# Token embedding: three fp32r products of split operands replaced by one plain fp32 product in blocks of 64 channels

## The edit

The weights and the input stay plain fp32, and the three products become one. The 192 output channels stand in three blocks of 64: block A holds channels 0 to 63, block B channels 64 to 95 and then 160 to 191, and block C channels 96 to 159. Two groups are handled together. For each of them block A is written to partitions 0 to 63 of a PSUM bank and block B to partitions 64 to 127 of the same bank; block C of the first group and block C of the second share a third bank in the same way. The bias becomes a row of the weights against a row of ones in the padding of x. The input comes in whole groups into four slots, and a slot is loaded again when the pair that used it has ended. The loops over groups are written out instead of being loops of the engines. The diff, without its empty lines and the first lines of the file:

```diff
@@ -119,52 +108,43 @@
     def embed(self):
         nc, inp, hT = self.nc, self.inp, self.hT
         x_d = inp["x"][:, :, 0:N * PATCH]
-        HB = GB // 2
+        SLOTS = 4
+        KB = CH + 1
         with ExitStack() as ctx:
             sb = lambda name, shape, dt=F32: ctx.enter_context(nc.sbuf_tensor(name, shape, dt))
             sem = lambda name: self.semaphore(ctx, name)
             w_nat = sb("tok_w", [96, 2, CH * PATCH])
-            wT_high, wT_low = sb("tok_wT_high", [96, PATCH, C], F32R), sb("tok_wT_low", [96, PATCH, C], F32R)
-            bias = sb("tok_bias", [128, 2])
-            xs = [sb(f"x_half{a}", [96, HB, N * PATCH]) for a in range(2)]
-            high = [sb(f"x_high{i}", [96, GB, N * PATCH], F32R) for i in range(2)]
-            low = [sb(f"x_low{i}", [96, GB, N * PATCH], F32R) for i in range(2)]
+            wT = sb("tok_wT", [96, PATCH, 3, 64])
+            xs = [sb(f"x_group{s}", [96, GB, N * PATCH]) for s in range(SLOTS)]
             psT = [ctx.enter_context(nc.psum_tensor(f"tok_psT{i}", [128, 512], F32)) for i in range(2)]
-            psY = [[ctx.enter_context(nc.psum_tensor(f"tok_y{i}{k}", [128, 512], F32)) for k in range(2)]
-                   for i in range(2)]
+            psAB = [[ctx.enter_context(nc.psum_tensor(f"tok_ab{i}{j}", [128, 512], F32)) for j in range(2)] for i in range(2)]
+            psC = [ctx.enter_context(nc.psum_tensor(f"tok_c{i}", [128, 512], F32)) for i in range(2)]
             w_in, b_in = sem("tok_w_in"), sem("tok_b_in")
-            x_in = [sem(f"x_in{a}") for a in range(2)]
-            turned, wT_high_made, wT_made = sem("tok_turned"), sem("tok_wT_high_made"), sem("tok_wT_made")
-            wT_padded = sem("tok_wT_padded")
-            padded, const_made = sem("tok_padded"), sem("const_made")
-            high_made = [sem(f"x_high_made{i}") for i in range(2)]
-            low_made = [sem(f"x_low_made{i}") for i in range(2)]
-            split_done = [sem(f"x_split{a}") for a in range(2)]
-            y_done = [sem(f"y_done{i}") for i in range(2)]
-            y_kept_act = [sem(f"y_kept_act{i}") for i in range(2)]
-            y_kept_dve = [sem(f"y_kept_dve{i}") for i in range(2)]
+            x_in = [sem(f"x_in{s}") for s in range(SLOTS)]
+            turned, wT_made = sem("tok_turned"), sem("tok_wT_made")
+            wT_padded, x_padded, const_made = sem("tok_wT_padded"), sem("x_padded"), sem("const_made")
+            y_done, y_kept_act, y_kept_dve = sem("y_done"), sem("y_kept_act"), sem("y_kept_dve")
             block = ctx.enter_context(nc.Block())
-            half = lambda a: slice(HB * a, HB * a + HB)
             @block.sync
             def _(sp):
                 sp.dma_start(w_nat[:, :, :], inp["L0_tok_W"].rearrange("(h e) f -> e h f", h=2)).then_inc(w_in, 16)
-                sp.dma_start(bias[0:CA, 0:1], inp["L0_tok_b"][0:CA].rearrange("(e a) -> e a", a=1)).then_inc(b_in, 16)
-                sp.dma_start(bias[0:CB, 1:2], inp["L0_tok_b"][CA:C].rearrange("(e a) -> e a", a=1)).then_inc(b_in, 16)
-                for a in range(2):
-                    sp.wait_ge(padded, a + 1)
-                    sp.dma_start(xs[a][0:CH, :, :], x_d[HB * a:HB * a + HB].rearrange("b c t -> c b t")).then_inc(x_in[a], 16)
-                with sp.Fori(0, G - 1) as g:
-                    for a in range(2):
-                        sp.wait_ge(split_done[a], g + 1)
-                        sp.dma_start(xs[a][0:CH, :, :], x_d[bass.ds((g + 1) * GB + HB * a, HB)].rearrange("b c t -> c b t"))\
-                          .then_inc(x_in[a], 16)
+                for g in range(G):
+                    if g < SLOTS:
+                        sp.wait_ge(x_padded, g + 1)
+                    else:
+                        sp.wait_ge(y_done, (g - SLOTS) // 2 + 1)
+                    sp.dma_start(xs[g % SLOTS][0:CH, :, :], x_d[GB * g:GB * g + GB].rearrange("b c t -> c b t"))\
+                      .then_inc(x_in[g % SLOTS], 16)
+                    if g == 0:
+                        sp.wait_ge(wT_padded, 1)
+                        for at, e in ((0, 0), (64, 64), (96, 160), (128, 96)):
+                            n = 64 if at in (0, 128) else 32
+                            sp.dma_start(wT[CH:KB, 0, :, :].rearrange("a c e -> a (c e)")[:, at:at + n],
+                                         inp["L0_tok_b"][e:e + n].rearrange("(a e) -> a e", a=1)).then_inc(b_in, 16)
             @block.gpsimd
             def _(pool):
@@ -183,96 +163,63 @@
                         mm = pe.transpose(psT[k % 2][0:CH, 96 * j:96 * j + 96], src, self.ident[0:96, 0:96])
                     mm.then_inc(turned, 1)
                 pe.wait_ge(wT_made, PATCH // 2)
-                for s in range(2):
-                    pe.sem_inc(y_done[s], 1)
-                with pe.Fori(0, G // 2) as i:
-                    for s in range(2):
-                        pe.wait_ge(low_made[s], i * 2 + 2)
-                        pe.wait_ge(y_kept_act[s], i + 1)
-                        pe.wait_ge(y_kept_dve[s], i + 1)
-                        parts = ((wT_high, low[s]), (wT_low, high[s]), (wT_high, high[s]))
-                        for n, (w, x) in enumerate(parts):
-                            for k in range(2):
-                                cols, rows = seg(k)
-                                for p in range(PATCH):
-                                    mm = pe.matmul(psY[s][k][0:rows, 0:GT], w[:, p, cols], x[:, :, p:N * PATCH:PATCH],
-                                                   start=(n == 0 and p == 0), stop=(n == 2 and p == PATCH - 1))
-                        mm.then_inc(y_done[s], 1)
-            def over_groups(eng, split, keep):
-                split(0, 0)
-                with eng.Fori(0, G // 2 - 1) as i:
-                    split(i, 1)
-                    keep(i, 0)
-                    split(i + 1, 0)
-                    keep(i, 1)
-                split(G // 2 - 1, 1)
-                keep(G // 2 - 1, 0)
-                keep(G // 2 - 1, 1)
-            two_weights = lambda w, k: w[0:CH, 2 * k:2 * k + 2, :].rearrange("c p e -> c (p e)")
+                pe.wait_ge(b_in, 64)
+                for i in range(G // 2):
+                    s = i % 2
+                    pe.wait_ge(x_in[2 * i % SLOTS], 16 * (2 * i // SLOTS) + 16)
+                    pe.wait_ge(x_in[(2 * i + 1) % SLOTS], 16 * (2 * i // SLOTS) + 16)
+                    if i >= 2:
+                        pe.wait_ge(y_kept_act, i - 1)
+                        pe.wait_ge(y_kept_dve, i - 1)
+                    for p in range(PATCH):
+                        x = [xs[(2 * i + j) % SLOTS][0:KB, :, p:N * PATCH:PATCH] for j in range(2)]
+                        flags = dict(start=(p == 0), stop=(p == PATCH - 1))
+                        for j in range(2):
+                            pe.matmul(psAB[s][j][0:64, 0:GT], wT[0:KB, p, 0, :], x[j], **flags)
+                            pe.matmul(psAB[s][j][64:128, 0:GT], wT[0:KB, p, 1, :], x[j], **flags)
+                        pe.matmul(psC[s][0:64, 0:GT], wT[0:KB, p, 2, :], x[0], **flags)
+                        mm = pe.matmul(psC[s][64:128, 0:GT], wT[0:KB, p, 2, :], x[1], **flags)
+                    mm.then_inc(y_done, 1)
             @block.vector
             def _(dve):
-                for a in range(2):
-                    dve.memset(xs[a][64:96, :, :], 0.0).then_inc(padded, 1)
+                dve.memset(wT[64:96, :, :, :], 0.0).then_inc(wT_padded, 1)
+                for s in range(SLOTS):
+                    dve.memset(xs[s][64:96, :, :], 1.0).then_inc(x_padded, 1)
                 dve.wait_ge(const_made, 5)
                 dve.tensor_reduce(self.half_mask[:, :], self.head_mask[:, :].rearrange("p (r s) -> p s r", s=2), AX.X, ALU.add)
                 dve.wait_ge(const_made, CONSTANTS)
-                for w in (wT_high, wT_low):
-                    dve.tensor_copy(w[64:96, :, :], self.zeros[64:96, :].rearrange("c (a e) -> c a e", a=1).to_broadcast([32, PATCH, C]))\
-                       .then_inc(wT_padded, 1)
-                dve.wait_ge(wT_padded, 2)
-                for k in range(PATCH // 2):
-                    dve.wait_ge(wT_high_made, k + 1)
-                    dve.tensor_tensor(two_weights(wT_low, k), psT[k % 2][0:CH, 0:384], two_weights(wT_high, k).bitcast(F32),
-                                      ALU.subtract).then_inc(wT_made, 1)
-                dve.wait_ge(b_in, 32)
-                for s in range(2):
-                    dve.sem_inc(y_kept_dve[s], 1)
-                def split(i, s):
-                    for a in range(2):
-                        dve.wait_ge(high_made[s], i * 2 + a + 1)
-                        dve.tensor_tensor(low[s][:, half(a), :], xs[a][:, :, :], high[s][:, half(a), :].bitcast(F32),
-                                          ALU.subtract).then_inc(low_made[s], 1)
-                        dve.wait_ge(low_made[s], i * 2 + a + 1)
-                        dve.sem_inc(split_done[a], 1)
-                def keep(i, s):
```

(46 more changed lines are left out.)

## The computation

```python
CHANNELS, PATCH, EMBED = 90, 16, 192
B, C, T = x.shape                    # 64, 90, 750
n = T // PATCH                       # 46
patches = x[:, :, :n * PATCH].reshape(B, C, n, PATCH)
patches = patches.transpose(0, 2, 1, 3).reshape(B, n, C * PATCH)
h = jnp.einsum('bnf,ef->bne', patches, W) + b
...
h = h + attention0(layernorm(h))
h = h + experts0(layernorm(h))
h = h + attention1(layernorm(h))
h = h + experts1(layernorm(h))
```

## Where the time went without the edit

| Quantity | Value |
|---|---|
| Time, median of 3 runs | 2160.1 us (2159.77 to 2177.37) |
| Span of the profiled execution | 2157.5 us |
| TensorE busy (PE) | 1867.8 us, 87% of the span |
| Weight loads (PEld) | 1281.6 us, 59% |
| VectorE busy (DVE) | 990.2 us, 46% |
| ScalarE busy (ACT) | 619.7 us, 29% |

### One profiled run, no edit

The page is one execution under the profiler, slowest core; times in us unless marked ns, Lnnn a source line. Parts: engine busy times, 40 slices in busy tenths (PEclk is TensorE's granted clock), DMA queues, the critical chain, the costliest instruction groups (busy, mean ns, idle before and its releaser), DMA issues. The chain is left out here.

```text
span 2157.5 us, 28681 instructions
## 1 busy us (share of the span) xinstructions
PE 1867.8 (87%) x9483; PEld 1281.6 (59%) x9484; DVE 990.2 (46%) x2020; ACT 619.7 (29%) x920; POOL 179.1 (8%) x239
## 2 busy tenths in 40 slices
PE   5999978999998469957899999999997809999991
PEld 4888745666655447735555555555555806777771
DVE  4222064555544212224486778677766332222223
ACT  2222032232222012202165556555652201111110
POOL 1000000000000210040000000000000043000045
PEclk9999976878866579966899999999997558999996
DMA  5322000000001411110000000000000772111123
GB/s 139 79 61 57 0 11 1 0 0 0 0 0 38 125 40 31 33 50 9 0 1 1 0 0 0 0 0 0 0 0 0 182 233 69 32 33 33 33 71 88
DMA packets 70370, 78.15 MB, mean 36 GB/s; under 512 B 6836, under 2 KB 59767, under 8 KB 70330
## 3 DMA queue, kind: packets, MB, share of 16 engines
q1 hardware_dynamic: 63420, 64.10, 11.2%
q0 software_dynamic: 6912, 13.58, 2.1%
HBM read 47.87 MB, written 29.79 MB: 36 GB/s over the span
## 5 line engine op out<-in xcount | busy, mean ns | idle before, releaser
L927 PE MATMUL a_ps_ring<-a_kmix,a_q_masked 102*92 102x368 f32 x768 | 253.7, 475 | 14.5 <-ACT a_kmix L1014 8.1
L1676 PE MATMUL ffn_ps_hid<-ffn_w,ffn_xt 96*128 (+1 forms) x632 | 224.6, 498 | 0.6 <-issue 0.6
L1087 DVE SCALAR_TENSOR_TENSOR a_mid<-a_maps,a_conv_wide,a_mid 92x368 f32<-92x368 f32 x336 | 200.9, 598 | 11.9
L1726 ACT ACTIVATE ffn_hid<-ffn_ps_hid 128x768 f32<-128x768 f32 x79 | 64.1, 811 | 453.9 <-PE ffn_ps_hid L1676 453.9
L927 PEld LDWEIGHTS a_ps_ring<-a_kmix,a_q_masked 102*92 102x92 f32 x768 | 116.8, 159 | 118.4 <-issue 33.0
L1044 ACT ACTIVATE a_maps<-a_ps_ring 92x736 f32<-92x736 f32 x192 | 149.7, 780 | 118.0 <-PE a_ps_ring L927 118.0
L1693 PE MATMUL ffn_ps_y<-ffn_w,ffn_hidT 128*128 x948 | 167.2, 326 | 2.5 <-DVE ffn_hidT L1738 2.5
L902 PE MATMUL a_ps_ring<-xT,a_kmixT 96*96 (+3 forms) x512 | 164.9, 473 | 0.0
L1676 PEld LDWEIGHTS ffn_ps_hid<-ffn_w,ffn_xt 96*128 96x128 f32 (+1 forms) x632 | 116.8, 195 | 68.4 <-issue 7.2
L1693 PEld LDWEIGHTS ffn_ps_y<-ffn_w,ffn_hidT 128*128 128x128 f32 x948 | 152.2, 190 | 3.5 <-issue 3.0
L1734 DVE COPY ffn_xt<-ffn_ps_x_turned 96x256 f32<-96x256 f32 x79 | 33.2, 420 | 212.9 <-PE ffn_ps_x_turned L1664 212.9
(11 more groups left out here) (237 smaller groups left out, 2715.8 us busy)
## 6 DMA issues: line engine op xcount, KB each, us to landing
x_half<-in_x SPq DMA_DIRECT2D x16, 1035.0 KB, 7.9
ffn_x_tile<-ffn_sorted_x SPq DMA_DIRECT2D x79, 96.0 KB, 1.9
ffn_sorted_y<-ffn_y SPq DMA_DIRECT2D x79, 96.0 KB, 1.6
ffn_sorted_x<-zeros SPq DMA_DIRECT2D x1, 5088.0 KB, 18.6
ffn_sorted_y<-zeros SPq DMA_DIRECT2D x1, 5088.0 KB, 21.0
ffn_w<-in_L_ffn_W SPq DMA_DIRECT2D x2, 2304.0 KB
ffn_w<-in_L_ffn_W SPq DMA_DIRECT2D x8, 576.0 KB
ffn_sorted_x<-zeros SPq DMA_DIRECT2D x1, 2496.0 KB, 10.3
```

The lines of the kernel that those rows point to most:

```text
L927: mm = pe.matmul(ring[job % 2][0:NN, j, 0:O1 * N], qm[:, p // 3, p % 3, b, :], kmix[:, p // 3, b, :, :], start=True, stop=True)
L1087: ins = dve.scalar_tensor_tensor(out=mid[p % 2][:, :, :], in0=m[:, :, o, :], scalar=const(p, W2 + o), in1=mid[p % 2][:, :, :], op0=ALU.mul ...
L1676: mm = pe.matmul(psH[s][:, half, 0:F // 2], xt[s][0:r, k, :], w1[k][0:r, :, :].rearrange("c e f -> c (e f)")[:, bass.ds(e * F + half * (F ...
L1726: act.activation(hid[s][:, :].rearrange("p (a f) -> p a f", a=2), psH[s][:, :, 0:F // 2], func).then_inc(h_kept[s], 1)
```

## A guess before measuring

The prediction took TensorE to bound the embedding: 2160 - 120 (halves at once) + 2 (later start) = 2042 us at best, 2085 with loads in the way, likeliest 2054, 8 in 10 within 2036 to 2108.

## Measured

Run time went up by 1.2%.

The changed kernel takes 2176.9 us, the median of 14 runs (2168.19 to 2191.69), where the kernel before takes 2159.82 us beside it (14 runs, 2134.56 to 2177.37). The ratio is 1.0123, with a 95% interval from 1.0087 to 1.0159: slower by 1.2%, where 5% faster was forecast. The profiled execution has a span of 2175.2 us.

A forecast was written before the change was run, and what follows sets the result against it.

The forecast's parts named there:

- The price of the record: Embedding products: a plain fp32 record at full clock takes about the same as an fp32r record, 0.31 us against 307 ns.
- The gain of 120 us: Embedding products: 240 us one after another become 120 us if two 64-column halves run at once.
- The halves: Embedding: two 64-column products running at once, on which the gain hangs wholly; no row showed two halves together.
- weight loads: Embedding: about 160 ns for 96 columns, hidden under a record; if each half waits, up to 165 us in all.
- The rival that the prediction named: Embedding halves run one after another, sharing the array's input; ends at 2168 us; within 1% 0.12, slower 0.05.
- The granted clock: Embedding before the change: TensorE busy throughout from 80 to 100 us, 307 ns a record at granted clock 1.00.
- The start: First embedding product, after four longer fills and 64 short weight copies: at 28 to 33 us, 2 us later.
- The forecast's 2085 us, with loads in the way: Whole kernel if each embedding half must wait for its own weight load: 2085 us, against 2042 at best.
- the stage's other work: Embedding: ScalarE and VectorE do not set the end; a pair's 4 MB input fits in its 30 us.

## Afterwards

### Why the prediction was wrong

**The price of the record was set too low, and this is the main cause.** The prediction took a plain fp32 record of 368 tokens at 0.31 us, read from a later stage at full clock, and set it equal to the fp32r record of the embedding, also 0.31 us. That later stage reads neighbouring columns; the embedding reads every sixteenth. With that step a plain fp32 record takes 0.62 us even alone in the array: joining two blocks of 64 channels to one product of 128 gave a median of 0.619 us, at a granted clock of 1.00 and of 0.50. The changed stage spent 220.0 of its 240.7 us at a recorded 1.00, so the clock does not explain it. Putting a step between the columns of a product in the second attention, and nothing else, raised its records from 0.31 to 0.66 us at clock 1.00. So the change needs 384 pairs of records at about 0.62 us, 238 us (240.7 measured), and the kernel before needed 768 records at 0.312 us (239.5 measured). The gain of 120 us was taken back by records of double length. That the embedding would be fast at 1.00 on neighbouring columns is not shown: the run that tried it kept 0.61 us between pairs and held no rise of the clock.

**The halves did what was hoped.** The prediction called it open whether two products of 64 channels, each in half of the array, run at once, and made the whole gain hang on it. They do: the two start 0.04 us apart, and a pair takes the 0.62 us that one 128-channel record takes alone. Their weight loads, for which it allowed up to 165 us in all, stayed hidden, at 0.15 us each. (In the embedding before, a load of 96 columns took 0.25 us, not the 0.16 that the prediction gives.) The Trainium skill, "TensorE: Matmul & The Clock Gate", "Measured speedup vs the span model", gives 2.38 times for three column tiles; here two tiles gave two times. The rival that the prediction named, halves queueing for one input, came near the right time (2168 us) by a cause that the runs refute: with two groups read side by side and two PSUM banks written, the pairs stayed 0.62 us apart, and a lone record was no faster.

**The step was in the diff and was not priced.** Both kernels have it in the moving operand, and it seemed neutral because it stayed. For plain fp32 records it is not neutral at a recorded 1.00: 0.31 us with neighbouring columns, 0.62 us with the step. At 0.50 it hardly shows: 0.61 us with neighbours in the norm, 0.62 with the step. The fp32r records took 0.312 us on the same step, but at a clock that the trace does not record, so whether the step costs them anything at 1.00 is not shown. The Trainium skill, "SBUF — State Buffer", "Specifications (TRN2)", says that full bandwidth needs at least two accesses to a 16-byte line and that each crossing to a new one costs. That agrees in direction: at 1.00 plain records took 0.62 us with the embedding's step of 64 bytes and 0.66 us with one of 32 in the attention, against 0.31 us on neighbouring columns. That section gives no size for the cost.

**The granted clock was read too trustingly.** The profile shows 1.00 in the embedding before, and the prediction built on it. But the norm's plain records just after it took 0.61 us from 270.4 to 275.6 us under the same 1.00, and 0.31 us from there on. Two windows of the kernel before, of 2 us each, show four and eight records under the same printed clock (length; PE busy; PEclk; DMA):

```profile
272.00:274.00 2.00, 2.00 (x4) 1.00 0.00 0
...
276.00:278.00 2.00, 2.00 (x8) 1.00 0.00 0
```

The first change that the trace holds is at 275.6 us; ahead of it the column proves nothing. Most likely, though it is not shown, the embedding before ran at 0.50, as the norm's first records did. Then the prediction set an fp32r record at 0.50 beside a plain record at 1.00. At 0.50 a plain record takes 0.61 us, twice the 0.312, with no step at all.

**The smaller terms.** The start was forecast 2 us later, within 28 to 33 us; it moved from 28.8 to 34.0 us, because a pair waits for two whole groups of input, and the load of the second was issued only at 16.4 us, when its slot had been filled. Copying out four half blocks at the end of the stage adds 1.8 us. With 1.2 us in the products, the stage loses 8.2 us. The forecast's 2085 us, with loads in the way, leaves out its own 2 us (2160 - 240 + 165 + 2 = 2087); nothing hangs on that. That the stage's other work is off the path was right: input never stopped TensorE after the first pair.

**What remains of the 17 us.** In the two profiled executions 12.7 us fall in the first attention, whose instructions did not change: 326.0 us at a mean clock of 0.79 before, 338.7 us at 0.75 after. In every trace kept, this goes with the embedding ahead of it. All six with plain fp32 products there (235 to 267 us long) have the attention at 338.7 to 344.7 us and 0.73 to 0.75; the kernel before and the one with bf16 products (132 us) have it at 326.0 and 326.2 us and 0.79. So the change probably brings the lower clock with it, but the kernel before was traced only once, and why the clock differs is open. The 8.2 us are not fixed either: the same changed embedding, traced again in the run that altered the second attention, took 247.1 us for its products, and the norm began at 284.8 us instead of 278.6 (270.4 before). The kernel before by itself ranges from 2134.6 to 2177.4 us over 14 runs and has a median of 2172.7 us in 19 later ones, so the loss of 1.2% holds for the runs taken side by side.

### What to carry to other kernels

Price a product from rows with the same element type, the same step in the moving operand and a recorded clock; a record of the same size in another stage is no price when its columns are neighbours and yours are not. Before counting on packing halves into the array, look whether a lone record runs at its full speed: here packing doubled the throughput of records that the step had made twice as long. Neighbouring columns in the moving operand are worth trying, but check that the clock then rises: here the kernel with neighbouring columns, which reads other input values and is a test of time alone, took 0.9964 of the time before (0.9914 to 1.0014), and no rise was recorded in the stage.

### What the runs showed of the hardware that was not expected

- Two 64-channel products side by side cost one record's time, 0.62 us for both, but going back and forth between 128-channel and 64-channel products costs: 4.18 us a sample position with eight records, two pairs of them halves, against 3.70 us with six pairs of halves.
- With a step put in the moving operand of the second attention its granted clock fell too: the stage, at 1.00 before, stood at 0.50 from 1090.5 to 1105 us while stepped records ran. In the changed embedding stepped records ran for 220.0 us at 1.00 and 17.1 us at 0.50, so the step does not settle the clock by itself.
- A lone bf16 record on every thirty-second 2-byte element took 0.60 us, about the same as plain fp32 on every sixteenth 4-byte element and twice the fp32r record's 0.312 us. The clock is recorded neither under the bf16 nor under the fp32r records, and why the two differ is open.
- In the two runs of the embedding on neighbouring columns no rise of the clock was recorded in over 230 us of unbroken products. Why is open, and so is what that layout would bring at full clock.
